# Attention and routed feed-forward on eight cores: the place of the first P V product, and VectorE masking one pair of round 2 by a minimum

## The chip, the cores and the metric

The kernel runs on the 8 cores of one Trainium2 chip. Each core takes 2 of the 16 batch rows and runs the same program on its own data, with no exchange between cores. The metric is the device time of the slowest core in microseconds. Times inside the profiled execution are counted from the start of that core's span.

## The reference, cut to what matters

```python
def _L0_xattn_ref(mask, encodings, w_in, b_in, w_out, b_out, w_ct, b_ct, local_size):
    x = jnp.transpose(mask, (0, 2, 1))
    qkv = x @ w_in.T + b_in                       # T = 256 positions, 8 heads of size 8
    scores = jnp.einsum('bqhd,bkhd->bhqk', q, k) / jnp.sqrt(jnp.asarray(d, q.dtype))
    band = jnp.abs(idx[:, None] - idx[None, :]) <= local_size      # local_size = 64
    scores = jnp.where(band[None, None], scores, neg)
    attn = jax.nn.softmax(scores, axis=-1)
    o = jnp.einsum('bhqk,bkhd->bqhd', attn, v).reshape(n, t, e)
    o = jnp.transpose(o @ w_out.T + b_out, (0, 2, 1))
    y = jax.nn.relu(o) * encodings
    return jnp.einsum('nit,io->not', y, w_ct) + b_ct[None, :, None]

x = x + _L0_xattn_ref(_layernorm(x, axis=-1), ctx_2048, ...)
x = x + _L0_ffn_ref(_layernorm(x, axis=-1), ...)   # 8 experts, the best 2 of each row, and a shared one
```

The change lies in the attention: scores, their maxima, exponentials, the band, and the product of the exponentials P with V.

## The kernel before

A core has 2 batch rows with 8 heads each, 16 heads in all, taken in four rounds of four heads (r = 0 to 3, heads g = 0 to 3). The four heads sit on four groups of 32 partitions. Because of the band, each half of 128 rows meets only 192 columns.

For every round TensorE makes the scores twice. `score` writes scores with the query on the partition into `s_ps`, one bank for each head; VectorE adds the band mask to them and takes each row's maximum (`maxima`). `score_t` writes the transposed scores (key on the partition) into `t_ps`. The eight maxima of a round are split into two bf16 parts (`max_head`, `max_rest`), turned into rows by TensorE (`turn_max`), copied to SBUF as `mrow`, and subtracted from the transposed scores by small matmuls (`less_max`, 2 partitions deep, bf16). ScalarE then takes the exponential of a pair of heads at a time into `pt` (`exp`; pair FIRST is heads 0 and 1, SECOND heads 2 and 3). The exponentials outside the band are set to 0: in rounds 0 to 2 by four `affine_select` of GpSimd for each pair, in round 3 by TensorE, which adds the mask before the exponential (`band_t`). `outputs(j)` is P V of round j, with a column of ones in V for the denominators, into a PSUM bank (`pv_bank`); VectorE turns the result (`turn_outputs`), takes the reciprocals and divides.

The order on every engine is that of the code; each engine is a queue of its own, and semaphores join them. The part around the change is the end of this pipeline on TensorE: `turn_max(2)`; then a block of eight transposed score products (two heads of round 2 and two of round 3, "the transposed block"), which in round 3 lie in the banks `s_ps[0]` and `s_ps[1]` and so wait for the maxima of heads 0 and 1 of round 3; `less_max` of both pairs of round 2; `outputs(0)` into `s_ps[2]`; `band_t(FIRST)`; `turn_max(3)`; `outputs(1)`; `less_max(3, FIRST)`; the last transposed scores with their band and subtraction; `outputs(2)` and `outputs(3)`. VectorE takes the maxima of round 3, then serves P V round by round; after the first turn of outputs it copies the `mrow` of round 3, for which `less_max(3, FIRST)` waits. After `outputs(3)` come the output projection, the second layer norm and the experts, which the change leaves alone.

Of the kernel before, what the change touches and what calls it, by code (L numbers as in the profile page):

```python
# [12 lines left out]
P = 128  # L13
# [15 lines left out]
FIRST, SECOND = (0, 1), (2, 3)  # L29
PE_BAND = ROUNDS - 1  # L30
HALVED = NE - 2
ORDER = [SHARED] + list(range(NE))
# [17 lines left out]
def build(nc, x, ctx_in, pack_early, pack_masks, pack_late, w_ffn, out):  # L50
    with ExitStack() as st:
# [3 lines left out]
        def ps(name):  # L55
# [10 lines left out]
        col = [slice(P * n, P * n + P) for n in range(2)]  # L66
        pv_bank = [s_ps[2], t_ps[0], t_ps[1], s_ps[3]]
        down_bank = [t_ps[2], t_ps[3], s_ps[2], s_ps[3]]
# [12 lines left out]
        identb = sb("identb", [P, P], BF16)  # L81
        bandb = sb("bandb", [P, 2, W], BF16)
        minus = sb("minus", [P, P], BF16)
        ones = nc.const_aps.tensor(1.0, [P, P], BF16)
# [36 lines left out]
            fill_ready minus_ready identb_ready tiny_ready stat1_done mv1_done ve1_done mhalf_ready rs1_done xn_ready  # L121
            k_done q_done k_ready q0_ready q_ready v_done v_ready bandb_ready
            s_done max_done head_ready mparts_ready mt_done mrow_ready last_mrow_ready t_done exp_done band_done
            pv_done o1_ready rden_ready o2_ready oT_ready o_done xb_ready xmid_ready y_ready x2_done
# [9 lines left out]
        def maxed(r, g):  # L134
            return G * r + g + 1
# [8 lines left out]
        def t_bank(r, g):  # L144
            return s_ps[g] if r == ROUNDS - 1 and g in FIRST else t_ps[g]

# [29 lines left out]
        def _(act):  # L176
# [24 lines left out]
            def exp(r, pair):  # L201
                act.wait_ge(S["t_done"], exped(r, pair))
                ps_all = s_all if r == ROUNDS - 1 and pair == FIRST else t_all
                act.activation(pt[:, r, pair[0]:pair[1] + 1, :, :].rearrange("p g t w -> p g (t w)"),  # L204
                               ps_all[:, pair[0]:pair[1] + 1, 0:2 * W],
                               ACT.Exp, scale=float(D) ** -0.5).then_inc(S["exp_done"], 1)
# [31 lines left out]
        def _(pool):  # L238
# [9 lines left out]
            pool.tensor_scalar(xc[:, :], xin[:, :], mv1[:, 0:1], None, ALU.subtract).then_inc(S["xc_ready"], 1)  # L248

            for r in range(ROUNDS):  # L250
                if r == PE_BAND:
                    continue
                for pair in (FIRST, SECOND):
                    pool.wait_ge(S["exp_done"], exped(r, pair))
                    for kt in range(2):
                        edge = BAND * (1 + kt)
                        low, high = pt[:, r, pair[0]:pair[1] + 1, kt, 0:edge], pt[:, r, pair[0]:pair[1] + 1, kt, edge:W]
                        pool.affine_select(out=low, in_=low, compare_op=ALU.is_ge, fill=0.0, base=BAND - BAND * kt,  # L258
                                           pattern=[[0, 2], [1, edge]], channel_multiplier=-1)
                        ins = pool.affine_select(out=high, in_=high, compare_op=ALU.is_ge, fill=0.0,  # L260
                                                 base=BAND + BAND * kt - edge, pattern=[[0, 2], [-1, W - edge]],
                                                 channel_multiplier=1)
                    ins.then_inc(S["band_done"], 1)
# [4 lines left out]
        def _(dve):  # L268
# [72 lines left out]
            max_rest(ROUNDS - 1)  # L341
            for j in range(ROUNDS):
                turn_outputs(j)
                if j == 0:
                    dve.wait_ge(S["mt_done"], ROUNDS)
                    dve.tensor_copy(mrow[:, ROUNDS - 1, :].rearrange("p (t q) -> p t q", t=2),
                                    turned(ROUNDS - 1)).then_inc(S["last_mrow_ready"], 1)
                reciprocal(j)
                divide(j)
# [116 lines left out]
        def _(pe):  # L466
# [94 lines left out]
            def outputs(j):  # L561
                b, hh = j // 2, j % 2
                if j == 0:
                    pe.wait_ge(S["v_ready"], 1)
                    pe.wait_ge(S["max_done"], maxed(last, 2))
                elif j == 1:
                    pe.wait_ge(S["exp_done"], exped(last - 1, FIRST))
                if j == PE_BAND:
                    pe.wait_ge(S["exp_done"], exped(j, SECOND))
                else:  # L570
                    pe.wait_ge(S["band_done"], 2 * (j + 1))
                for kt in range(2):
# [15 lines left out]
            for r in range(last):  # L588
# [10 lines left out]
                turn_max(r)  # L599
                if r + 1 < last:  # L600
                    less_max(r, FIRST)
            wait_scores_t(last - 1, SECOND)
            pe.wait_ge(S["max_done"], maxed(last, FIRST[1]))
            for kt in range(2):
                for g in SECOND:
                    score_t(last - 1, g, kt)
                for g in FIRST:
                    score_t(last, g, kt)
            less_max(last - 1, FIRST)
            less_max(last - 1, SECOND)  # L610
            outputs(0)
            pe.wait_ge(S["bandb_ready"], 1)
# [9 lines left out]
            outputs(3)  # L622

            for c in range(2):
                pe.matmul(o_ps[c][:, 0:P], ident, b_o.to_broadcast([P, P]), start=True, stop=False)
# [150 lines left out]
```

## Time and profile before

| what | us |
|---|---|
| median of 3 runs (lowest, highest) | 48.27 (47.3, 48.44) |
| the profiled execution, its own time | 47.34 |
| its span, slowest core (core 6) | 45.5 |
| spans of the 8 cores | 44.3 to 45.5 |

| engine | busy us | share of the span |
|---|---|---|
| TensorE matmul | 39.5 | 87% |
| TensorE weight load | 28.4 | 62% |
| VectorE | 29.8 | 65% |
| ScalarE | 15.9 | 35% |
| GpSimd | 11.1 | 24% |

The time of an execution is the span and 1.84 us around it (47.34 - 45.5). A matmul in float32 is shown as two instructions, so `outputs`, eight matmuls, is a row of 16. Ends of matmuls are modelled, so the distance between starts of groups tells more of TensorE than the durations. Of the chain that ended last 65% of the span is TensorE and 9% VectorE.

### The profile page before, as it was taken

To read this page: it belongs to the slowest core of one execution; us is meant where nothing else is said; L and a number is where in the kernel's file an instruction comes from. 1 tells how busy PE (TensorE), PEld (TensorE's weight loads), DVE (VectorE), ACT (ScalarE), POOL (GpSimd) and SP (SyncE) were. 2 spreads that over 40 slices of the span, in tenths; PEclk is the share of its full clock that TensorE was granted. 3 is DMA by queue.
4 is the path that set the end of the run, shared out by engine and by line. 5 is a ranking of instruction groups with operands and counts; after the bars stand their busy time and mean duration, and the time that the engine had idled before them with its cause. 6 is when DMAs were issued, how large, how long until landed. Compare 5 with 4: busy or idle time off the path is not lost.

```text
span 45.5 us, 1145 instructions; the slowest of 8 cores (44.3 to 45.5 us)
## 1 busy us (share of the span) xinstructions
PE 39.5 (87%) x415; PEld 28.4 (62%) x416; DVE 29.8 (65%) x153; ACT 15.9 (35%) x37; POOL 11.1 (24%) x33
## 2 busy tenths in 40 slices
PE   2999987999859968899998997899999999999500
PEld 1421194855537566574644796799999999898300
DVE  2006315199995997984943967706968989978920
ACT  3900008980037669439255000245143222102000
POOL 4900480000001995965960000050000000000000
PEclk9999999999999999999999999999999999999999
DMA  0396699899999895000000000000000000000012
GB/s 0 76 187 114 191 332 310 259 299 300 316 324 340 316 372 208 8 0 0 14 0 0 0 0 0 0 0 0 14 0 0 0 0 0 0 0 0 0 47 68
DMA packets 1444, 4.66 MB, mean 102 GB/s; under 512 B 160, under 2 KB 928, under 8 KB 1056
## 3 DMA queue, kind: packets, MB, share of 16 engines
q1 hardware_dynamic: 1296, 4.54, 33.6%
q10 hardware_dynamic: 144, 0.07, 0.5%
q8 instruction: 3, 0.05, 0.4%
q14 instruction: 1, 0.01, 0.0%
HBM read 4.47 MB, written 0.13 MB: 101 GB/s over the span
## 4 chain that ended last, share of the span: by engine, by line
PE 65%; DVE 9%; ACT 6%; DMA 6%; issue 5%; POOL 1%; DVEq 1%; ACTq 0%; POOLq 0%
PE s_ps L492 11%; PE s_ps L661 11%; PE t_ps L661 7%; DMA xin<-x 6%; PE t_ps L498 4%; PE t_ps L687 4%; PE s_ps L574 4%; PE t_ps L556 3%; PE t_ps L483 2%; DVE masked L304 2%; PE t_ps L469 2%; PE s_ps L687 2%; DVE acc L407 2%; ACT pt L204 2%; ACT mrow L199 2%
## 5 line engine op out<-in xcount | busy, mean ns | idle before, releaser
L304 DVE CUSTOM_DVE_ANT_0 masked<-s_ps,masks 128x192 f32<-128x192 f32 x32 | 9.7, 350 | 2.3 <-PE s_ps L492 2.3
L492 PE MATMUL s_ps<-k,qm 32*128 32x192 f32 x64 | 6.5, 342 | 0.6 <-ACT k L185 0.2
L469 PE MATMUL t_ps<-const-bfloat16-1.0 128*128 128x512 bf16 (+1 forms) x16 | 6.1, 537 | 0.9 <-PEq L770 0.8
L498 PE MATMUL t_ps<-qm,k 32*128 32x192 f32 x56 | 6.4, 346 | 0.1
L258 POOL TENSOR_SCALAR_AFFINE_SELECT pt<-pt 128x128 f32<-128x128 f32 (+1 forms) x12 | 4.2, 354 | 9.3 <-ACT pt L204 9.3
L204 ACT ACTIVATE pt<-t_ps 128x768 f32<-128x768 f32 x7 | 5.6, 811 | 2.4 <-PE t_ps L556 2.4
L492 PEld LDWEIGHTS s_ps<-k,qm 32*128 32x128 f32 x64 | 4.7, 184 | 2.2 <-issue 1.5
L661 PE MATMUL s_ps<-xn2T,wffn 128*128 128x128 f32 x32 | 4.8, 279 | 0.0
L661 PEld LDWEIGHTS s_ps<-xn2T,wffn 128*128 128x128 f32 x32 | 4.5, 191 | 0.5 <-issue 0.2
L469 PEld LDWEIGHTS t_ps<-const-bfloat16-1.0 128*128 128x128 bf16 x17 | 1.9, 120 | 4.4 <-issue 2.2
L498 PEld LDWEIGHTS t_ps<-qm,k 32*128 32x128 f32 x56 | 4.4, 184 | 0.3 <-issue 0.3
L260 POOL TENSOR_SCALAR_AFFINE_SELECT pt<-pt 128x256 f32<-128x256 f32 (+1 forms) x12 | 4.2, 350 | 0.0
L230 ACT ACTIVATE th<-s_ps 128x128 f32<-128x128 f32 x7 | 1.9, 276 | 5.3 <-PE s_ps L661 5.3
L661 PE MATMUL t_ps<-xn2T,wffn 128*128 128x128 f32 x24 | 3.7, 275 | 0.0
L241 POOL TENSOR_TENSOR rs<-ve,mhalf 128x1 f32<-128x1 f32 x2 | 1.1, 564 | 8.6 <-DVE ve L280 8.6
L661 PEld LDWEIGHTS t_ps<-xn2T,wffn 128*128 128x128 f32 x24 | 3.2, 192 | 0.0
L556 PE MATMUL t_ps<-mrow,minus 2*128 2x192 bf16 x28 | 2.1, 243 | 1.0 <-ACT mrow L199 1.0
L304 DVE DVE_READ_ACCUMULATOR2_ANT mx<- 128x1 f32 x32 | 2.6, 80 | 0.0
L687 PE MATMUL t_ps<-wffn,g 128*128 128x256 f32 x8 | 2.5, 390 | 0.0
L199 ACT CAST mrow<-t_ps 128x256 bf16<-128x256 f32 x3 | 1.1, 372 | 3.7 <-PE t_ps L545 3.7
L687 PE MATMUL s_ps<-wffn,g 128*128 128x256 f32 x8 | 2.2, 380 | 0.0
L374 DVE SCALAR_TENSOR_TENSOR u<-th,s_ps 128x128 f32<-128x128 f32 x7 | 2.0, 281 | 0.3 <-ACT th L230 0.3
(115 smaller groups left out, 67.7 us busy)
## 6 DMA issues: line engine op xcount, KB each, us to landing
wffn<-w_ffn SPq DMA_DIRECT2D x3, 1152.0 KB, 12.0
masks<-pack_masks SPq DMA_DIRECT2D x1, 256.0 KB, 4.8
late<-pack_late SPq DMA_DIRECT2D x1, 205.0 KB, 5.4
early<-pack_early SPq DMA_DIRECT2D x1, 197.0 KB, 3.5
xin<-x SPq DMA_DIRECT2D x1, 128.0 KB, 2.9
ctx<-ctx_in SPq DMA_DIRECT2D x1, 128.0 KB, 5.3
out<-acc ACTq DMA_DIRECT2D x1, 64.0 KB, 1.6
out<-acc SPq DMA_DIRECT2D x1, 64.0 KB, 1.6
```

The lines of the kernel that those rows point to most:

```text
L199: act.copy(mrow[:, r, :].rearrange("p (t q) -> p t q", t=2), turned(r)).then_inc(S["mrow_ready"], 1)
L204: act.activation(pt[:, r, pair[0]:pair[1] + 1, :, :].rearrange("p g t w -> p g (t w)"), ps_all[:, pair[0]:pair[1] + 1, 0:2 * W], ACT.Exp, ...
L258: pool.affine_select(out=low, in_=low, compare_op=ALU.is_ge, fill=0.0, base=BAND - BAND * kt, pattern=[[0, 2], [1, edge]], channel_multipl ...
L260: ins = pool.affine_select(out=high, in_=high, compare_op=ALU.is_ge, fill=0.0, base=BAND + BAND * kt - edge, pattern=[[0, 2], [-1, W - edge]],
L304: ins = dve.tensor_tensor_reduce(masked[:, r, g, qt, :], s_ps[g][:, W * qt:W * qt + W], band[:, qt, :], 1.0, NEG, ALU.add, ALU.max, mx[:, ...
L374: dve.scalar_tensor_tensor(out=u[:, i, :], in0=th[:, i, :], scalar=1.0, in1=hs[:, i, :] if i < RAW else hidden_slot(i)[0], op0=ALU.add, op ...
L469: pe.matmul(bank[:, 0:width], ones, ones_row[:, 0:width], start=True, stop=True)
L492: ins = pe.matmul(s_ps[g][:, W * qt:W * qt + W], qm[rows(g), r, P * qt:P * qt + P], k32[rows(g), BAND * qt:BAND * qt + W], start=True, sto ...
L498: pe.matmul(t_bank(r, g)[:, W * kt:W * kt + W], k32[rows(g), P * kt:P * kt + P], qm[rows(g), r, BAND * kt:BAND * kt + W], start=kt == 0, s ...
L556: ins = pe.matmul(t_bank(r, g)[:, W * kt:W * kt + W], minus[32 * g:32 * g + 2, :], mrow[32 * g:32 * g + 2, r, BAND * kt:BAND * kt + W], st ...
L661: return pe.matmul((h1, h3)[n], wffn[:, e, (2 * n + c) * P:(2 * n + c + 1) * P], xt[:, c, :], start=(c == 0), stop=(c == 1))
L687: pe.matmul(down_slot(i), g_[:, i, :], wffn[:, ORDER[i], 4 * P:], start=True, stop=True).then_inc(S["down_done"], 1)
```

## The change

`outputs(0)` moves ahead of the transposed block: it now stands right behind `turn_max(2)`, writes into `s_ps[0]` instead of `s_ps[2]`, and waits for the maximum of head 0 of round 3 alone. The two transposed heads of round 3 that lay in `s_ps[0]` and `s_ps[1]` now lie in `s_ps[1]` and `s_ps[2]`, so the transposed block waits for the maximum of head 2 instead of head 1. `less_max(2, FIRST)` is issued ahead of the transposed block, behind `outputs(0)`; `less_max(2, SECOND)` stays behind it.

The band of the second pair of round 2 leaves GpSimd. GpSimd makes, once, a tile `inside` (128 x 384) that holds 3e38 inside the band and 0 outside; VectorE then takes the minimum of `pt` and `inside` in one instruction over 128 x 768 elements, between its division for round 0 and its turn of the outputs of round 1. `outputs(2)` waits for it. `o_ps`, which reuses `s_ps[0]`, gets a wait for the first turn of outputs. The core of the diff:

```diff
-        pv_bank = [s_ps[2], t_ps[0], t_ps[1], s_ps[3]]
+        pv_bank = [s_ps[0], t_ps[0], t_ps[1], s_ps[3]]
...
-            return s_ps[g] if r == ROUNDS - 1 and g in FIRST else t_ps[g]
+            return s_ps[1 + g] if r == ROUNDS - 1 and g in FIRST else t_ps[g]
...
+            pool.wait_ge(S["masks_in"], 16)
+            pool.tensor_scalar(inside[:, :, :], band, -NEG, None, ALU.add).then_inc(S["inside_ready"], 1)
+
             for r in range(ROUNDS):
                 if r == PE_BAND:
                     continue
                 for pair in (FIRST, SECOND):
+                    if (r, pair) == DVE_BAND:
+                        continue
...
-            for j in range(ROUNDS):
+
+            def band_last():
+                dve.wait_ge(S["inside_ready"], 1)
+                dve.wait_ge(S["exp_done"], exped(*DVE_BAND))
+                r, (lo, hi) = DVE_BAND
+                part = pt[:, r, lo:hi + 1, :, :].rearrange("p g t w -> p g (t w)")
+                dve.tensor_tensor(part, part, inside[:, :, :].rearrange("p t w -> p (t w)").unsqueeze(1).to_broadcast([P, 2, 2 * W]),
+                                  ALU.min).then_inc(S["last_band_done"], 1)
+
+            turn_outputs(0)
+            dve.wait_ge(S["mt_done"], ROUNDS)
+            dve.tensor_copy(mrow[:, ROUNDS - 1, :].rearrange("p (t q) -> p t q", t=2),
+                            turned(ROUNDS - 1)).then_inc(S["last_mrow_ready"], 1)
+            reciprocal(0)
+            divide(0)
+            band_last()
+            for j in range(1, ROUNDS):
                 turn_outputs(j)
...
-                    pe.wait_ge(S["max_done"], maxed(last, 2))
+                    pe.wait_ge(S["max_done"], maxed(last, 0))
                 elif j == 1:
                     pe.wait_ge(S["exp_done"], exped(last - 1, FIRST))
                 if j == PE_BAND:
                     pe.wait_ge(S["exp_done"], exped(j, SECOND))
                 else:
-                    pe.wait_ge(S["band_done"], 2 * (j + 1))
+                    pe.wait_ge(S["band_done"], min(2 * (j + 1), 2 * DVE_BAND[0] + 1))
+                    if j == DVE_BAND[0]:
+                        pe.wait_ge(S["last_band_done"], 1)
...
-                if r + 1 < last:
-                    less_max(r, FIRST)
+                if r + 1 == last:
+                    outputs(0)
+                less_max(r, FIRST)
             wait_scores_t(last - 1, SECOND)
-            pe.wait_ge(S["max_done"], maxed(last, FIRST[1]))
+            pe.wait_ge(S["max_done"], maxed(last, 2))
             for kt in range(2):
                 for g in SECOND:
                     score_t(last - 1, g, kt)
                 for g in FIRST:
                     score_t(last, g, kt)
-            less_max(last - 1, FIRST)
             less_max(last - 1, SECOND)
-            outputs(0)
...
+            pe.wait_ge(S["o1_ready"], 1)
             for c in range(2):
                 pe.matmul(o_ps[c][:, 0:P], ident, b_o.to_broadcast([P, P]), start=True, stop=False)
```

On TensorE, from `turn_max(2)` (the first row, `identb,mparts`) to `turn_max(3)` (the last), the order before is this; `pt,v` is `outputs`, `mrow,minus` is `less_max`, `qm,k` the transposed block, `bandb,identb` is `band_t`:

```order
L545 MATMUL t_ps<-identb,mparts 32x128 x8
L498 MATMUL t_ps<-qm,k 128x192 x2
L498 MATMUL s_ps<-qm,k 128x192 x2
L498 MATMUL t_ps<-qm,k 128x192 x2
L498 MATMUL s_ps<-qm,k 128x192 x2
L556 MATMUL t_ps<-mrow,minus 128x192 x8
L574 MATMUL s_ps<-pt,v 32x192 x8
L524 MATMUL s_ps<-bandb,identb 128x384 x2
L545 MATMUL s_ps<-identb,mparts 32x128 x8
```

And the same stretch of TensorE in the changed kernel, whose line numbers are higher by 19 to 21:

```order
L564 MATMUL t_ps<-identb,mparts 32x128 x8
L595 MATMUL s_ps<-pt,v 32x192 x8
L575 MATMUL t_ps<-mrow,minus 128x192 x4
L517 MATMUL t_ps<-qm,k 128x192 x2
L517 MATMUL s_ps<-qm,k 128x192 x2
L517 MATMUL t_ps<-qm,k 128x192 x2
L517 MATMUL s_ps<-qm,k 128x192 x2
L575 MATMUL t_ps<-mrow,minus 128x192 x4
L543 MATMUL s_ps<-bandb,identb 128x384 x2
L564 MATMUL s_ps<-identb,mparts 32x128 x8
```

The eight `outputs(0)` matmuls went up past the block, and the eight subtractions are now four ahead of it and four behind; the number of matmuls is the same. On VectorE the changed kernel's order behind the maxima of round 3 is this (turn of outputs 0, `mrow`, reciprocal and division of round 0, the minimum, then round 1):

```order
L319 STREAM_TRANSPOSE o<-s_ps 128x256
L360 CAST mrow<-s_ps 128x256
L323 RECIPROCAL rden<-o 128x8
L327 TENSOR_TENSOR o<-o,rden 128x8x8
L355 TENSOR_TENSOR pt<-pt,inside 128x768
L319 STREAM_TRANSPOSE o<-t_ps 128x256
L323 RECIPROCAL rden<-o 128x8
L327 TENSOR_TENSOR o<-o,rden 128x8x8
```

Only the row with `pt,inside` is new there; the others stand in the order of before.

## Rows read from the trace of the kernel before

**Rows 1.** The cores: span and mean granted TensorE clock of the slowest core.
```profile
core 6: 45.5 us, clock 1.000
```

**Rows 2.** The chain that ended last: start us, us, what.
```profile
18.81 0.02 DVE mx L304
...
18.96 0.43 PE t_ps L498 x2
...
23.76 0.82 ACT pt L204
...
24.62 0.86 PE s_ps L574 x16
```

**Rows 3.** Timeline of TensorE, 16 to 24 us: start us, us, engine line op tiles.
```profile
16.33 0.34 PE L556 MATMUL t_ps<-mrow,minus 2*128 2x192 bf16 x4 [0.48 <-ACT mrow L199]
16.45 0.43 PE L498 MATMUL t_ps<-qm,k 32*128 32x192 f32 x2
...
18.52 0.29 PE L545 MATMUL t_ps<-identb,mparts 128*32 128x128 bf16 x8
...
19.69 0.38 PE L556 MATMUL t_ps<-mrow,minus 2*128 2x192 bf16 x8
19.99 0.86 PE L574 MATMUL s_ps<-pt,v 128*32 128x192 f32 x16
20.78 0.50 PE L524 MATMUL s_ps<-bandb,identb 128*128 128x384 bf16 x2
21.21 0.29 PE L545 MATMUL s_ps<-identb,mparts 128*32 128x128 bf16 x8
21.33 0.82 PE L574 MATMUL t_ps<-pt,v 128*32 128x192 f32 x16
...
23.38 0.34 PE L556 MATMUL t_ps<-mrow,minus 2*128 2x192 bf16 x4
23.65 0.86 PE L574 MATMUL t_ps<-pt,v 128*32 128x192 f32 x16
```

**Rows 4.** Timeline of VectorE, 19 to 26 us: third maximum's end, then P V.
```profile
19.29 0.08 DVE L304 DVE_READ_ACCUMULATOR2_ANT mx<- 128x1 f32 x1
...
20.18 0.20 DVE L298 TENSOR_TENSOR mparts<-mx,mparts 128x8 bf16<-128x8 f32 x1
...
21.56 0.42 DVE L346 CAST mrow<-s_ps 128x256 bf16<-128x256 f32 x1 [0.19 <-PE s_ps L545]
...
22.13 0.23 DVE L320 TENSOR_TENSOR o<-o,rden 128x64 f32<-128x64 f32 x1
...
22.99 0.32 DVE L320 TENSOR_TENSOR o<-o,rden 128x64 f32<-128x64 f32 x1
24.57 0.45 DVE L312 STREAM_TRANSPOSE o<-t_ps 128x256 f32<-128x256 f32 x1 [1.27 <-PE t_ps L574]
...
25.55 0.45 DVE L312 STREAM_TRANSPOSE o<-s_ps 128x256 f32<-128x256 f32 x1
```

**Rows 5.** Timeline of ScalarE, 18 to 22 us.
```profile
18.87 0.37 ACT L199 CAST mrow<-t_ps 128x256 bf16<-128x256 f32 x1 [0.49 <-PE t_ps L545]
20.10 1.51 ACT L204 ACTIVATE pt<-t_ps 128x768 f32<-128x768 f32 x2 [0.86 <-PE t_ps L556]
```

**Rows 6.** Timeline of GpSimd, 5 to 24 us.
```profile
5.77 0.93 POOL L248 TENSOR_SCALAR xc<-xin,mv 128x256 f32<-128x256 f32 x1 [0.55 <-DVE xn L284]
14.62 0.30 POOL L258 TENSOR_SCALAR_AFFINE_SELECT pt<-pt 128x128 f32<-128x128 f32 x1 [7.92 <-ACT pt L204]
...
20.98 0.29 POOL L258 TENSOR_SCALAR_AFFINE_SELECT pt<-pt 128x128 f32<-128x128 f32 x1 [0.92 <-ACT pt L204]
...
23.18 0.29 POOL L260 TENSOR_SCALAR_AFFINE_SELECT pt<-pt 128x128 f32<-128x128 f32 x1
```

**Rows 7.** VectorE by line and shape: instructions and count | busy us, mean ns.
```profile
L367 DVE TENSOR_TENSOR h3s<-t_ps,rsb 128x128 f32<-128x128 f32 x2 | 0.6, 281 | 0.0
L392 DVE TENSOR_TENSOR acc<-t_ps,xmid 128x256 f32<-128x256 f32 x1 | 0.4, 406 | 0.0
```

More of the change, by code:

```diff
@@ L30 @@
 PE_BAND = ROUNDS - 1
+DVE_BAND = (ROUNDS - 2, SECOND)
 HALVED = NE - 2
@@ L82, in build @@
         bandb = sb("bandb", [P, 2, W], BF16)
+        inside = sb("inside", [P, 2, W])
         minus = sb("minus", [P, P], BF16)
@@ L121, in build @@
             fill_ready minus_ready identb_ready tiny_ready stat1_done mv1_done ve1_done mhalf_ready rs1_done xn_ready
-            k_done q_done k_ready q0_ready q_ready v_done v_ready bandb_ready
-            s_done max_done head_ready mparts_ready mt_done mrow_ready last_mrow_ready t_done exp_done band_done
+            k_done q_done k_ready q0_ready q_ready v_done v_ready bandb_ready inside_ready
+            s_done max_done head_ready mparts_ready mt_done mrow_ready last_mrow_ready t_done exp_done band_done last_band_done
             pv_done o1_ready rden_ready o2_ready oT_ready o_done xb_ready xmid_ready y_ready x2_done
@@ L202, in exp @@
                 act.wait_ge(S["t_done"], exped(r, pair))
-                ps_all = s_all if r == ROUNDS - 1 and pair == FIRST else t_all
+                ps_all = s_all[:, 1:3] if r == ROUNDS - 1 and pair == FIRST else t_all[:, pair[0]:pair[1] + 1]
                 act.activation(pt[:, r, pair[0]:pair[1] + 1, :, :].rearrange("p g t w -> p g (t w)"),
-                               ps_all[:, pair[0]:pair[1] + 1, 0:2 * W],
+                               ps_all[:, :, 0:2 * W],
                                ACT.Exp, scale=float(D) ** -0.5).then_inc(S["exp_done"], 1)
@@ L341, in _ @@
             max_rest(ROUNDS - 1)
-            for j in range(ROUNDS):
+            def band_last():
[13 more added lines that the diff above has]
+            for j in range(1, ROUNDS):
                 turn_outputs(j)
[L344 to L347, printed above, removed]
                 reciprocal(j)
```

## Prediction

> **What bounds the kernel now.** I read the cores first: the slowest has a span of 45.5 us at a granted clock of 1.000, the upper of the two levels (2.4 GHz), so no term below is a matter of the clock [rows 1]. Then the chain of waits. From 18.96 us, where the transposed block starts, it stays on TensorE's queue until the subtraction behind which the last exponential starts at 23.76 us; that exponential takes 0.82 us and `outputs(3)` follows at 24.62 us [rows 2]. Third, the timelines of the engines over that stretch, for two questions: where does TensorE stand idle in it, and who else is close behind.
>
> TensorE stands idle once. `turn_max(2)` starts at 18.52 us and the transposed block only at 18.96 us [rows 2, 3], because that block overwrites a bank that VectorE reads until the maximum of head 1 of round 3 is out at 18.83 us (18.81 and 0.02) [rows 2]. Where the work behind a turn waits for nothing, it follows much sooner: `outputs(1)` starts 0.12 us behind the start of `turn_max(3)` (21.21 to 21.33) [rows 3]. So there is a hole of 0.44 - 0.12 = 0.32 us. Work that may go there, and that has to be done before 23.76 us anyway, shortens the chain by at most this much.
>
> **Part 1, `outputs(0)` into the hole.** The P V of round 0 needs the band of round 0, done by GpSimd well before: it began that round at 14.62 us and takes up round 2 at 20.98 us [rows 6]. It needs V, and the bank `s_ps[0]`, free with the maximum of head 0, two heads before the third. So it starts at 18.52 + 0.12 = 18.64 us, if it behaves as `outputs(1)` does. The rest of the sum is made of distances between starts of groups [rows 3]:
>
> - `outputs(0)` to what follows it: 20.78 - 19.99 = 0.79. That brings `less_max(2, FIRST)` to 19.43 us. Its `mrow` is ready at 18.87 + 0.37 = 19.24 us [rows 5], so it doesn't wait.
> - four subtractions to a block of scores: 16.45 - 16.33 = 0.12, so the block may start at 19.55 us. Its new wait is for the maximum of head 2, out at 19.29 + 0.08 = 19.37 us [rows 4]; at the distance that the old one showed (18.96 - 18.83 = 0.13, rows 2) the block could start at 19.50 us. That wait is hidden by 0.05 us only.
> - the block to the subtractions behind it: 19.69 - 18.96 = 0.73, so 20.28 us [rows 2, 3].
> - four subtractions to a group that uses all rows: 23.65 - 23.38 = 0.27, so `band_t(FIRST)` starts at 20.55 us [rows 3].
>
> Before, `band_t(FIRST)` started at 20.78 us, so this gives 0.23 us. That is the favourable end. The four subtractions cost a group of their own now, and the trace shows no `outputs` followed by a group of 2 partitions that waits for nothing and then by a block. If nothing of them overlapped they would cost their whole 0.34 us [rows 3] instead of 0.12, and 0.01 us would be left. I take 0.18 us, three quarters of the way to the favourable end, because the pair at 16.33 is the same two operations in the same order, only with another predecessor.
>
> **What goes along.** The 0.18 us is worth something only if all that the chain meets later moves too. `turn_max(3)` would start at 21.03 us; its input is ready at 20.18 + 0.20 = 20.38 us [rows 4]. VectorE's copy of the last `mrow` starts 0.35 us behind the start of that turn (21.56 against 21.21) with VectorE idle ahead of it [rows 3, 4]; in the new order it has its first turn of outputs behind it by then (from 20.4 us, 0.45 long), so it moves up by the same 0.18. ScalarE: the exponentials of round 2 start at 20.10 and take 1.51 for two [rows 5]. The first is now released by subtractions at 19.43 + 0.34 = 19.77 us; the second by those at 20.28 + 0.34 = 20.62 us. Both end earlier than before, the second near 21.4 instead of 21.61 us, and the scores that reuse its banks come behind 22 us. So the last exponential moves from 23.76 to about 23.58 us, and `outputs(3)` with it. Behind it is a chain of the same instructions as before.
>
> **Part 2, the minimum on VectorE.** The trace has no operation of 128 x 768 on VectorE. The nearest rows are two-input operations: 281 ns for 128 elements a partition, 406 ns for 256 [rows 7]; that is 125 ns for 128 more, and 281 + 5 x 125 = 906 ns for 768. From above I bound it by three separate ones of 256, 3 x 406 = 1.22 us; from below by nothing, as all of it may lie in idle time. I take 0.91 us, which the slope of two rows gives.
>
> Where it stands VectorE has room. Before, it did the division of round 0 from 22.13 to 22.36, round 1 until 22.99 + 0.32 = 23.31, and then stood idle for 1.27 us until `outputs(2)` came, at 24.57 us [rows 4]. The minimum goes in behind that first division (its exponentials are done by then), both ends of that stretch move by the same 0.18, and 0.91 fits into 1.27 with 0.36 us left. Queued behind it are the turn, the reciprocal and the division of round 1, for which nobody waits before `turn_back` after round 3. The other one who waits is `outputs(2)`: it starts at 23.65 us [rows 3], and the minimum would end at 22.36 + 0.91 = 23.27 us on the time axis of before, plus 0.13 for a signal as above. Covered by 0.25 us. Cost: nothing. Without cover each us of it would cost one, since rounds 2 and 3 follow with VectorE nearly full (24.57, then 25.55) [rows 4].
>
> **Part 3, GpSimd.** It loses four selections, the last of which ended at 23.18 + 0.29 = 23.47 us [rows 6]. `outputs(2)` followed at 23.65, but 0.27 us behind its subtractions, and the exponential before `outputs(3)` ends later than it does, so nothing is won. It gains the tile `inside`: 0.93 us for 256 elements [rows 6] makes 1.4 us for 384, in an idle stretch of 7.92 us [rows 6]. Cost: nothing. The extra waits on TensorE (one on the minimum, one on a turn of outputs long past) cost nothing that a row shows.
>
> The two-input rows bear on one more thing. The division of round 1 took 0.32 us while GpSimd was selecting, that of round 0 took 0.23 [rows 4]. By the page "SBUF — State Buffer" of the Trainium skill (section "Who interferes with whom") a VectorE instruction with two inputs in SBUF and a GpSimd instruction that reads SBUF exclude each other for their whole length. The one slow division agrees with it; the other began during a selection too and was not slow. What it would do is the fifth case below.
>
> **Sum.** -0.18 + 0 + 0 = -0.18 us. The profiled execution's 47.34 us becomes 47.16 us, 0.4% less. The runs shown have a median of 48.27 us, with 47.3 to 48.44 among three: the profiled execution is at their lower edge. Set against the median, the same saving gives 48.27 - 0.18 = 48.09, about 48.1 us, and that is the time I state.
>
> **The cases.**
> 1. The forecast: the hole is filled, 0.01 to 0.23 us saved, 47.1 to 47.3 us for such an execution. For it: every later wait has room. Chance 0.70.
> 2. It doesn't do what it says. The wait is only moved: the block now waits for the third maximum, 0.54 us later than for the second (19.37 against 18.83), and the margin is 0.05 us. If `outputs(0)` began when the old block did, at 18.96, less the 0.13 for a signal, the sum would end at 20.75, 0.03 earlier than before: 47.3 us, no change; with `less_max` unhidden as well 47.5 us. Against it: `outputs(1)` behind `turn_max(3)` shows no such delay. Chance 0.13.
> 3. Slower: VectorE becomes the bound at the minimum. It decides from 1.27 us on; each further us is lost whole, 1.45 us uses up the gain, and 2% more than before needs 1.27 + 0.18 + 0.95 = 2.4 us. At twice the 0.91, 1.82 us, the loss is 0.55 less 0.18: 47.7 us. For it: no row has this size, a second input that is repeated, or output over an input. Against it: the slope of the rows. Chance 0.08.
> 4. More than the forecast: the 0.27 us from the last subtractions to `outputs(2)` and the like are partly waits for GpSimd or for signals, and go too. With the whole hole of 0.32 and as much again at `outputs(2)`: 46.7 us; more than 2% needs several such. Chance 0.07.
> 5. The exclusion bites. GpSimd's eight selections of round 2 take from 20.98 to 23.47 us [rows 6], 0.31 us each; the four that remain start with the first exponential, at about 20.6, and end before 22.0 us, ahead of the minimum. If they ran late and the minimum had to wait for two of them, 0.62 us, that exceeds the 0.36 of room by 0.26: 47.4 us. Chance 0.02.
>
> **The range.** Cases 1, 2 and 5 hold 0.85 and lie between 47.1 and 47.5 us for an execution like the profiled one, or up to 48.5 us at the upper end of the runs shown. The median of a new set may fall anywhere in the spread of 1.1 us that three runs have, so the range is 47.0 to 48.6 us. About 2% is what a measurement of this kernel can tell from no change. Over 2% faster needs the far part of case 4 (0.03); over 2% slower the far part of case 3 (0.03); the rest, 0.94, is within.
>
> **What the new profile would show.** `outputs(0)` starts near 18.65 us, and the block near 19.5 with its idle time before it under 0.1 us (an idle of more, released by VectorE's maxima, is case 2). `band_t(FIRST)` starts at 20.55 to 20.65. The minimum takes 0.9 to 1.0 us from 22.1 us and the idle time ahead of the turn of round 2 falls from 1.27 to about 0.4. `outputs(2)` is released by nothing but its queue; the last exponential starts near 23.6. The prediction is wrong if the minimum takes over 1.3 us, if `outputs(2)` waits for VectorE, or if `outputs(0)` starts later than 18.8 us.

## The result, and the profile after

| | before | changed |
|---|---|---|
| runs in us | 48.27, 48.44, 47.3, 46.96 | 48.27, 48.12, 50.47, 48.31 |
| median | 47.78 | 48.29 |
| slowest core's span in the profiled execution | 45.5 | 46.4 |
| its mean granted clock | 1.000 | 0.963 |

The ratio of the comparison is 1.023, with an interval of 1.013 to 1.034: slower, by 1.3% at least; whether by 2% the interval leaves open. To read this number one has to know that the comparison leaves out executions that a program's clock disturbed, that of before it kept the two near 47.1 us, and that of the changed kernel it kept the three near 48.2 us, although each of them has one core that lost its clock for a while. The rest of this document is about this sentence.

The view of the cores, of the changed kernel, for the slowest and the fastest core (the other six are at 44.5 to 44.8 us and 1.000):

```profile
core 0: 46.4 us, clock 0.963
...
core 4: 44.2 us, clock 1.000
```

Seven cores are faster than the slowest of before [rows 1]; one is 1.6 us or more behind them. The granted clock in 40 slices, from the page:

```profile
PEclk9999999999985569999999999999999999999999
```

and the view of stretches for TensorE on core 0 (us, TensorE busy, instructions, granted clock, DMA share, GB/s):

```profile
13.00:13.60 0.60, 0.38 (x8) 1.00 1.14 323
13.60:17.00 3.40, 3.32 (x44) 0.51 0.93 330
17.00:18.00 1.00, 0.60 (x16) 0.96 0.34 118
```

The same stretch on core 4:

```profile
13.60:17.00 3.40, 2.78 (x58) 1.00 0.98 316
```

For 3.4 us core 0 was at the lower of the two levels (0.51 of 2.4 GHz) and issued 44 matmul instructions where core 4 issued 58. From `turn_max(0)` to `turn_max(2)` it took 7.14 us; the cores at full clock took 5.94. This loss of 1.20 us, less the 0.24 us that the new order saves (below), is the 0.9 us by which core 0 exceeds the slowest core of before (46.4 against 45.5), to within 0.1 us. It ended at 17 us, and the first instruction that the change moved on TensorE came at 19.72 us. What the change did is in the timeline of TensorE on core 0, behind that stretch (columns as in [rows 3]):

```profile
19.59 0.29 PE L564 MATMUL t_ps<-identb,mparts 128*32 128x128 bf16 x8
19.72 0.82 PE L595 MATMUL s_ps<-pt,v 128*32 128x192 f32 x16
20.47 0.34 PE L575 MATMUL t_ps<-mrow,minus 2*128 2x192 bf16 x4
20.59 0.43 PE L517 MATMUL t_ps<-qm,k 32*128 32x192 f32 x2
...
21.31 0.36 PE L575 MATMUL t_ps<-mrow,minus 2*128 2x192 bf16 x4
21.61 0.50 PE L543 MATMUL s_ps<-bandb,identb 128*128 128x384 bf16 x2
22.03 0.29 PE L564 MATMUL s_ps<-identb,mparts 128*32 128x128 bf16 x8
...
24.20 0.34 PE L575 MATMUL t_ps<-mrow,minus 2*128 2x192 bf16 x4
24.47 0.86 PE L595 MATMUL t_ps<-pt,v 128*32 128x192 f32 x16
```

`outputs(0)` follows the turn by 0.13 us. From `turn_max(2)` to `band_t(FIRST)` it is 21.61 - 19.59 = 2.02 us against 20.78 - 18.52 = 2.26 before [rows 3]: 0.24 us saved. Neither the block nor `less_max(2, FIRST)` waits. From `turn_max(3)` to the subtraction ahead of the last exponential it is 2.17 us, as before (23.38 - 21.21) [rows 3]. VectorE on core 0:

```profile
22.95 0.23 DVE L327 TENSOR_TENSOR o<-o,rden 128x64 f32<-128x64 f32 x1
23.10 0.95 DVE L355 TENSOR_TENSOR pt<-pt,inside 128x768 f32<-128x768 f32 x1
23.96 0.45 DVE L319 STREAM_TRANSPOSE o<-t_ps 128x256 f32<-128x256 f32 x1
...
24.68 0.23 DVE L327 TENSOR_TENSOR o<-o,rden 128x64 f32<-128x64 f32 x1
25.40 0.45 DVE L319 STREAM_TRANSPOSE o<-t_ps 128x256 f32<-128x256 f32 x1 [0.49 <-PE t_ps L595]
```

The minimum takes 0.95 us, and the idle time that followed fell from 1.27 us [rows 4] to 0.49. GpSimd on core 0 makes its tile early and is done with round 2 before the minimum starts:

```profile
6.25 1.17 POOL L253 TENSOR_SCALAR inside<-masks 128x384 f32<-128x384 f32 x1
...
21.73 0.29 POOL L265 TENSOR_SCALAR_AFFINE_SELECT pt<-pt 128x128 f32<-128x128 f32 x1 [0.61 <-ACT pt L206]
...
22.69 0.29 POOL L267 TENSOR_SCALAR_AFFINE_SELECT pt<-pt 128x128 f32<-128x128 f32 x1
```

So the schedule did what the prediction said, and the time went the other way. Two theories. **A, chance:** the clock falls on one core or another of every one of these kernels, and the slowest core sets the time. **B, cause:** a part of the change provokes the fall; only the tile `inside` stands ahead of 14 us.

### The profile page after: what moved, and what is told of

Same layout as the page of the kernel before. It is cut to its first block, busy times and chain, and to the rows that moved or that the text cites. A ratio compares the mean times of both kernels' runs of the same rounds, so it can differ in the third digit from the quotient of the medians.

```text
span 46.4 us, 1146 instructions; the slowest of 8 cores (44.2 to 46.4 us)
## 1 busy us (share of the span) xinstructions
PE 40.8 (88%) x416; PEld 29.9 (64%) x416; DVE 30.8 (66%) x154; ACT 16.1 (35%) x37; POOL 11.0 (24%) x30
## 4 chain that ended last, share of the span: by engine, by line
PE 82%; ACT 5%; issue 3%; DVE 3%; DVEq 1%
PE s_ps L511 14%; PE t_ps L488 13%; PE s_ps L682 11%; PE t_ps L682 7%; PE t_ps L517 5%; PE t_ps L708 4%; PE t_ps L502 4%; PE t_ps L575 4%; PE s_ps L595 3%; PE s_ps L708 2%; PE t_ps L564 2%; DVE acc L426 2%; ACT pt L206 2%; ACT mrow L201 2%; PE t_ps L664 2%
## 5 line engine op out<-in xcount | busy, mean ns | idle before, releaser
L511 PE MATMUL s_ps<-k,qm 32*128 32x192 f32 x64 | 7.7, 387 | 0.6 <-ACT k L187 0.2
L517 PE MATMUL t_ps<-qm,k 32*128 32x192 f32 x56 | 7.5, 402 | 0.0
L511 PEld LDWEIGHTS s_ps<-k,qm 32*128 32x128 f32 x64 | 5.5, 212 | 2.0 <-issue 1.3
L265 POOL TENSOR_SCALAR_AFFINE_SELECT pt<-pt 128x128 f32<-128x128 f32 (+1 forms) x10 | 3.5, 350 | 9.3 <-ACT pt L206 9.3
L517 PEld LDWEIGHTS t_ps<-qm,k 32*128 32x128 f32 x56 | 5.3, 215 | 0.0
L267 POOL TENSOR_SCALAR_AFFINE_SELECT pt<-pt 128x256 f32<-128x256 f32 (+1 forms) x10 | 3.5, 349 | 0.0
L575 PE MATMUL t_ps<-mrow,minus 2*128 2x192 bf16 x28 | 2.6, 261 | 1.0 <-ACT mrow L201 1.0
L575 PEld LDWEIGHTS t_ps<-mrow,minus 2*128 2x128 bf16 x28 | 1.2, 100 | 2.3 <-ACT mrow L201 1.7
```

Source lines behind the costliest of these rows:

```text
L511: ins = pe.matmul(s_ps[g][:, W * qt:W * qt + W], qm[rows(g), r, P * qt:P * qt + P], k32[rows(g), BAND * qt:BAND * qt + W], start=True, sto ...
L517: pe.matmul(t_bank(r, g)[:, W * kt:W * kt + W], k32[rows(g), P * kt:P * kt + P], qm[rows(g), r, BAND * kt:BAND * kt + W], start=kt == 0, s ...
L575: ins = pe.matmul(t_bank(r, g)[:, W * kt:W * kt + W], minus[32 * g:32 * g + 2, :], mrow[32 * g:32 * g + 2, r, BAND * kt:BAND * kt + W], st ...
```

## The experiments

### The two kernels again, and each part alone

`c1_before` and `c2_both` are the two kernels without an edit. `c3_order_only` is the changed kernel with all bands of rounds 0 to 2 on GpSimd:

```diff
-            pool.tensor_scalar(inside[:, :, :], band, -NEG, None, ALU.add).then_inc(S["inside_ready"], 1)
...
-                    if (r, pair) == DVE_BAND:
-                        continue
...
-            band_last()
...
-                    pe.wait_ge(S["band_done"], min(2 * (j + 1), 2 * DVE_BAND[0] + 1))
-                    if j == DVE_BAND[0]:
-                        pe.wait_ge(S["last_band_done"], 1)
+                    pe.wait_ge(S["band_done"], 2 * (j + 1))
```

`c4_min_only` is the kernel before with those same lines added, the wait of `outputs(2)` for the minimum among them.

> The kernel before, unchanged, as a control. Theory A (chance): a stretch of about 3 us at half clock falls on one or another of the 8 cores of any of these kernels, ahead of everything that the change moves, and the slowest core then sets the time. Then this kernel too shows cores with a mean clock near 0.963 and spans near 46.3 us in a good part of its executions, and its ratio to before is 1.00 within 1%. Theory B (cause): a part of the change provokes the half clock. Then all cores here stay at 1.000, apart from disturbed executions, and no time is at 48.1 us or above without such a core.

> The changed kernel, unchanged, beside its controls on the same chip. Theory A: as many cores near 0.963 as in the kernel before, and a ratio of 0.99 to 1.00, since each core alone should be 0.24 us (0.5%) shorter. Theory B: in nearly every execution one core or more near 0.963, a time near 48.2 us and a ratio of 1.02.

> The new order on TensorE and the new banks alone; GpSimd does all bands of rounds 0 to 2, no tile inside, no minimum. Both theories: the distance from turn_max(2) to turn_max(3) is 2.44 us as in the changed kernel (2.68 before), the time 0.2 us (0.4%) under before if no core loses its clock. Theory B in its form with the tile inside as the cause (the only new instruction ahead of 14 us): no half clock here, ratio 0.995. Theory A: half clock as often as in the others.

> The minimum on VectorE and the tile inside on GpSimd alone, in the old order of TensorE. Expected of the schedule: the minimum takes 0.95 us in idle time of VectorE, the distance from turn_max(2) to turn_max(3) stays at 2.68 us, ratio 1.00. Theory B with the tile inside as the cause: a core near 0.963 in nearly every execution, ratio 1.02. Theory A: as often as in the others.

Of every execution the span and the clock of each core are known, so one can count those in which some core's mean clock was at or below 0.963, the value of core 0 above. Such a core is called fallen from here on:

| kernel | executions | with such a core | median us |
|---|---|---|---|
| before (first set of comparisons) | 29 | 17 | 48.18 |
| c1_before | 12 | 5 | 47.29 |
| c2_both | 14 | 7 | 47.97 |
| c3_order_only | 6 | 2 | 47.0 |
| c4_min_only | 12 | 7 | 48.34 |

Theory B falls: the kernel before has such a core in 22 of 41 executions, more than half, without the tile and without the new order, and the kernel with the tile alone (7 of 12) and the changed one (7 of 14) have no clear excess. The ratios to before are 0.995 (0.992 to 0.998) for the kernel before against itself, 0.997 (0.992 to 1.003) for the changed kernel, 0.991 (0.987 to 0.994) for the order alone and 0.997 (0.990 to 1.004) for the minimum alone. The control misses 1 by 0.5%, so no whole-time ratio of this kernel resolves a saving of that size; the 1.023 of the first comparison didn't come again. The medians are a mixture of two heaps: in `c1_before` the executions without such a core lie at 46.88 to 47.36 us, those with one at 48.12 to 48.30.

One execution of `c2_both` fits neither heap by its clock: 48.51 us, with one core at 46.5 us and a reading of 1.000. Two of `e2_both_fill_hold` below are like it (48.54 and 50.34 us, one core each at 46.7 and 48.4), and the kernel before has such a core as well (46.8 us at 1.000, in an execution of 50.56 us beside a fallen core). Every other core with a reading above 0.964 took 46.1 us or less. None of the four was profiled. Their spans are those of fallen cores, so the clock may have fallen unseen by the reading; another cause isn't excluded.

The distances in the traces resolve it. From `turn_max(2)` to `turn_max(3)` it is 2.68 or 2.69 us on all 8 cores of the profiled kernel before, and 2.44 us on 6 of 8 cores of the changed one (the other two are told of below). In `c3_order_only` it is 2.44 on 5 of 8 cores, in `c4_min_only` 2.68 or 2.69 on 6 of 8. From `turn_max(3)` on, up to the output projection, all of them take 5.68 or 5.69 us. So the order is worth 0.24 us on a core, and the minimum nothing in these distances. The two turns on core 0 of `c3_order_only` and on core 0 of `c4_min_only`:

```profile
17.59 0.29 PE L558 MATMUL t_ps<-identb,mparts 128*32 128x128 bf16 x8
...
20.03 0.29 PE L558 MATMUL s_ps<-identb,mparts 128*32 128x128 bf16 x8
```

```profile
17.61 0.30 PE L559 MATMUL t_ps<-identb,mparts 128*32 128x128 bf16 x8
...
20.29 0.29 PE L559 MATMUL s_ps<-identb,mparts 128*32 128x128 bf16 x8
```

The mean span of those cores that kept their clock (0.995 or more) agrees for the order: 44.84 us in `c1_before`, 44.82 in `c4_min_only`, 44.60 in `c3_order_only`; in `c2_both` it is 44.72, where half of the 0.24 us shows.

### What lets the clock fall

On the two profiled cores that lost it (core 0 of the changed kernel, core 7 of `c2_both`) it fell at 13.5 to 13.7 us, 0.45 to 0.5 us behind the end of the wait of 0.48 us for the first `mrow`. Both had also been late to get the upper clock at the start. The weight loads of the query and key projection at 5 to 7 us, of core 0 of the changed kernel (ns min/median/max):

```profile
L502 PEld LDWEIGHTS t_ps<-xn,early x8: 215/333/337, 5.4 to 6.8; 128*128 128x128 f32 x8
```

and of its core 4:

```profile
L502 PEld LDWEIGHTS t_ps<-xn,early x8: 186/192/192, 5.1 to 5.9; 128*128 128x128 f32 x8
```

The median of 333 ns against 192 suggests that core 0 did this work at the lower clock, though its granted clock reads 1.00 there. Core 4 of the kernel before, with nearly as slow a projection (median 311 ns), kept the clock later, and core 5 of `d4_before_less` below, with a median of 192 ns, lost it for the longest time, so this doesn't decide. The page "TensorE: Matmul & The Clock Gate" of the Trainium skill (Part 1) says that the activity monitor runs free, without regard to when a kernel starts, so that the moment of the change of clock differs from run to run. The trace agrees in that cores with the same instructions differ; it doesn't show why they do.

Three kernels put two filler matmuls of 512 columns into that wait, one takes two away from a row of five ahead of round 1:

```diff
                 turn_max(r)
+                if r == 0:
+                    keep_warm(2, t_ps[3])
```

```diff
-        WARM_X, WARM_STAT, WARM_ROOT, WARM_MAX = 7, 2, 1, 5
+        WARM_X, WARM_STAT, WARM_ROOT, WARM_MAX = 7, 2, 1, 3
```

> The kernel before with two 512-column filler matmuls behind turn_max(0), where TensorE waits 0.48 us for mrow. On the cores that lost their clock it fell at 13.5 to 13.7 us, right behind that wait, and came back at about 17 us. Theory A (chance, and this wait is what lets the clock fall): no or almost no core at 0.963 in the undisturbed executions, median near 47.2 us instead of 48.2, no execution near 48.2 us. If the wait has nothing to do with it: a core at 0.963 in about half of the executions as before, time unchanged. The fillers fit into the wait, so the distances from turn_max(0) to turn_max(1) stay at 2.97 us.

> The changed kernel with the same two fillers. Theory A: as for the kernel before with fillers, no core at 0.963; and since the clock no longer decides, the median is 0.24 us under that of the kernel before with fillers, near 46.95 us (ratio to the kernel before with fillers 0.995). Theory B (the change provokes the half clock): cores at 0.963 remain here and not there.

> The new order alone, with fillers. If the minimum on VectorE costs nothing: the same time as the changed kernel with fillers, within 0.1 us. If the two parts collide (cores of the order-only kernel had a mean span of 44.60 us against 44.72 to 44.83 in the changed kernel): 0.1 to 0.2 us less than it.

> The kernel before with 3 filler matmuls instead of 5 ahead of round 1 (at 9.4 us), so that TensorE stands idle some 0.43 us more there. Theory A: the clock falls on more cores and in nearly every execution, a median of 48.2 us or more, with none of the changed code in it. If the fall of the clock has nothing to do with how busy TensorE is ahead of it: as often as in the kernel before.

| kernel | executions | with a core at or below 0.963 | median us | highest us |
|---|---|---|---|---|
| before (second set of comparisons) | 29 | 15 | 48.13 | 52.12 |
| d1_before_fill | 12 | 0 | 47.18 | 47.55 |
| d2_both_fill | 12 | 0 | 47.19 | 47.74 |
| d3_order_fill | 12 | 0 | 47.10 | 47.55 |
| d4_before_less | 4 | 4 | 50.09 | 52.12 |

The fillers end the falls, in both kernels, and take 0.95 us off the median of the kernel before. They fit into the idle time of TensorE in that wait: on core 1 of `d1_before_fill` the last filler reaches up to the subtraction, which has no idle time ahead of it,

```profile
11.83 0.38 PE L469 MATMUL t_ps<-const-bfloat16-1.0 128*128 128x512 bf16 x1
12.15 0.34 PE L556 MATMUL t_ps<-mrow,minus 2*128 2x192 bf16 x4
```

and `turn_max(0)` and `turn_max(1)` stay 2.97 us apart on all cores. They aren't free all the same: the cores of `d1_before_fill` have a mean span of 45.02 us, those of the kernel before beside it that kept their clock 44.86. These 0.17 us are about what the late packet of the next section can explain, which cost the profiled cores of `d1_before_fill` 0.23 us on the mean and those of the two profiled kernels before 0.03. Against an execution without a fall the fillers win nothing.

Fewer fillers point the other way. Core 2 of `d4_before_less` waits ahead of round 1,

```profile
10.27 0.92 PE L492 MATMUL s_ps<-k,qm 32*128 32x192 f32 x8 [0.51 <-DVE mx L304]
```

and in that execution two cores lost the clock, core 5 from 12.9 to 26.4 us:

```profile
core 2: 46.5 us, clock 0.963
...
core 5: 49.9 us, clock 0.863
```

This kernel has nothing of the change in it and 0.4 us more idle time at 10 us, and its median is 2 us higher. It has only 4 executions: at the rate of the kernel before (15 of 29) all four would show a fall one time in 14. 8 of its 32 cores fell, against 24 of 232. So it supports what the fillers show, that idle time of TensorE ahead of 13.6 us makes the fall likely, and doesn't prove it by itself. Which core falls in which execution isn't explained by any run.

The second expectation for `d2_both_fill` missed: with the clock out of the way it should have been 0.24 us under `d1_before_fill`, and the medians are the same. The mean span of its cores is lower, by 45.02 - 44.79 = 0.23 us; the slowest core's isn't. For `d3_order_fill` the first case came out: its median is 0.09 us from that of `d2_both_fill`, its mean span 0.04 (44.83 against 44.79).

### What takes the saving back on some cores

Six cores of the changed kernel take 2.44 us from turn to turn, core 5 takes 2.54 and core 6 takes 2.82. The time is lost in one place, at `band_t(FIRST)` or a little ahead of it, and nothing in the program is waited for. Core 6 of the changed kernel:

```profile
19.78 0.48 PE L543 MATMUL s_ps<-bandb,identb 128*128 128x384 bf16 x2 [0.33 <-issue]
```

The kernel before has it too (`c1_before`: 2.77 and 3.05 on two cores), with the fillers it is more frequent and longer. Core 6 of `d2_both_fill`:

```profile
19.42 0.28 PE L575 MATMUL t_ps<-mrow,minus 2*128 2x192 bf16 x2
20.65 0.26 PE L575 MATMUL t_ps<-mrow,minus 2*128 2x192 bf16 x2 [0.96 <-issue]
```

The DMA view of this core for 18 to 19 us has what may have come late, one packet of 16 KB on an instruction queue behind the last of the expert weights (queue: packets, MB, share):

```profile
q1 hardware_dynamic: 10, 0.06, 13.2%
q8 instruction: 1, 0.02, 6.0%
```

It landed at 19.4 us here; on core 7, which lost nothing, at 18.1. The traces without fillers bear this out core by core. Of the 24 cores of the changed kernel, `c2_both` and `c3_order_only`, the 8 on which the packet landed 0.68 to 1.18 us behind the start of `turn_max(2)` lost 0.12 to 0.39 us, and the 16 on which it landed 0.49 us behind it or earlier lost nothing. Four kernels move the weights out of its way: the group with the shared expert goes first, and the group needed last is held until round 2's P V is done.

```diff
-            for n, (lo, hi) in enumerate(WGROUPS):
+            for n in (2, 0, 1):
+                lo, hi = WGROUPS[n]
+                if n == 1:
+                    sp.wait_ge(S["pv_done"], 3)
```

> The kernel before with the two fillers, and the expert weights loaded in another order: the group with the shared expert first, and the group of experts 3 to 5 held back until P V of round 2 is done (about 24 us). Question: some cores stand idle at band_t(FIRST), by 0.04 to 1.1 us, in every kernel with or without the change; the instruction packet of 16 KB that lands at 17.5 to 19.4 us, among the last weight packets, was late on just these cores. Theory C (fetching instructions behind the weight loads): the packet lands earlier and turn_max(2) to band_t(FIRST) is 2.26 us on all 8 cores; mean span of the cores 0.1 to 0.2 us under the 45.02 us of the same kernel without the hold. If the idle has another cause: it stays on some cores, span unchanged.

> The changed kernel with fillers and the held weights. Theory C: turn_max(2) to band_t(FIRST) 2.01 us on all 8 cores (it was 2.01 to 3.14 without the hold, mean 2.34), mean span of the cores near 44.55 us against 44.79, and a difference to the kernel before with fillers and hold of 0.24 us (0.5%) in span. Fastest kernel so far, near 46.8 us. Without theory C: as the changed kernel with fillers, 47.2 us.

> The new order alone, with fillers and held weights. If the minimum on VectorE is worth nothing and costs nothing: the same as the changed kernel with fillers and hold, within 0.05 us of mean span. If GpSimd's selections were what outputs(2) waits for in the new order, or the minimum gets in VectorE's way, they differ by 0.1 us or more.

> The changed kernel with held weights and without fillers. Theory A: the clock falls on a core near 13.6 us as often as without the hold, in about half of the executions, with median between 47 and 48.2 us. If the load traffic rather than TensorE's idle time were what lets the clock fall: no core at 0.963, since less is on the queues at 13.6 us. Theory C: no idle time at band_t(FIRST) in the cores at full clock.

| kernel | executions | with a core at or below 0.963 | median us | turn_max(2) to band_t(FIRST), all 8 cores |
|---|---|---|---|---|
| before (third set) | 35 | 22 | 48.2 | |
| e1_before_fill_hold | 12 | 1 | 47.33 | 2.25 to 2.26 |
| e2_both_fill_hold | 12 | 0 | 47.13 | 2.01 |
| e3_order_fill_hold | 12 | 0 | 47.0 | 2.00 to 2.01 |
| e4_both_hold | 12 | 6 | 47.67 | 2.01 |

The last column is as expected to 0.01 us on 32 of 32 cores. The spans fell short of the expectations: 44.95 us for `e1_before_fill_hold`, 0.07 us under the kernel without the hold where 0.1 to 0.2 was expected, and 44.73 us with a median of 47.13 for `e2_both_fill_hold`, where 44.55 and 46.8 were. In `d2_both_fill` it had been 2.01 to 3.14, above 2.3 on four cores. Core 6 of `e2_both_fill_hold`, with the DMA view of 13.3 to 14.4 us, where the packet now lies:

```profile
18.93 0.36 PE L578 MATMUL t_ps<-mrow,minus 2*128 2x192 bf16 x4
19.22 0.50 PE L546 MATMUL s_ps<-bandb,identb 128*128 128x384 bf16 x2
```

```profile
q1 hardware_dynamic: 31, 0.21, 45.8%
q8 instruction: 1, 0.02, 5.9%
```

So this idle time comes from a packet of instructions that arrives behind the weights. That the packet is TensorE's follows from TensorE being the engine that stands idle; the profile doesn't name the engine of the queue. The page "Runtime: NRT & Kernel Launch" of the Trainium skill (section "Instruction fetch mechanics") says that each engine's instruction memory is refilled in blocks of 16 KiB through a DMA queue of its own, at a cost that is mostly hidden. The size agrees with the packet (0.02 MB as rounded). Hidden it was on most cores, and cost up to 1.1 us where the weights were in its way.

`e4_both_hold` separates the two effects. Without fillers the clock falls in 6 of 12 executions as before, although the traffic behind 13.6 us is lighter (123 GB/s on its core 2 from 13.6 to 15 us, 270 on core 0 of `c2_both`); the hold removes the late instructions and not the falls, the fillers the falls and not the late instructions. The fillers don't end all of them with the hold in place: one execution of `e1_before_fill_hold` did have falls, on four cores of one die at 0.891 to 0.946, so with fillers and hold the count is 1 of 36, and the two executions of `e2_both_fill_hold` named above may belong to it.

The whole time is less clean. The mean span of the cores is 44.95 us for e1, 44.73 for e2 and 44.58 for e3: 0.22 and 0.37 us for the order, against 0.24 in the distances. The medians fall by 0.20 and 0.33. By its own terms the expectation for e3 (within 0.05 us of e2) missed: it is under e2 by 0.15 us of span. No distance explains this. Between `turn_max(0)` and the output projection the profiled executions of the two agree within 0.01 us, and behind the projection e3 took longer, by 0.09 us on the mean (18.76 against 18.67). It may lie ahead of them, where the arrival of `x` and the first clock change move `turn_max(0)` by up to 1 us from core to core, or be chance, or be a cost of the minimum that these traces don't hold. The two executions of e2 at 48.54 and 50.34 us, told of above, are part of it: without them e2 has a mean span of 44.69 us, 0.26 under e1 and 0.11 over e3, and a median of 47.04. The comparison with the kernel before on the same chip gives e3 a ratio of 0.993 (0.987 to 1.000); the medians of all executions are 47.0 and 48.2 us. It has the lowest median with fillers, and owes 0.87 us of the 1.2 to fillers and hold (the 47.33 us of e1).

## Why the prediction was wrong

- **"No term below is a matter of the clock."** This is the step that failed. It was read off one execution in which all 8 cores had 1.000 [rows 1]. It put the clock at nothing, without a reason for the other executions. Over half the executions of the kernel before (54 of 93 in the three sets) have a core that loses the upper clock, and that costs such a core 1.20 us (core 0 of the changed kernel), five times the saving that was being worked out. The chip's time is that of the slowest of 8 cores, so it is enough that it happens to one.
- **The spread of the three runs** was stated (47.3 to 48.44) and used as width of the range, but not explained. Two heaps 1.1 us apart are not a spread; they said that something with a fixed price happens in some runs and not in others. Setting -0.18 against their median gave 48.1 us, and the new median was 48.29, which is the heap with a fallen core again. That the stated time came within 0.2 us is luck: the saving of 0.24 us and the rate of the falls have nothing to do with each other.
- **The chances.** Over 2% slower got 0.03, and only through a minimum that takes too long. A comparison of 4 against 4 executions from two such heaps can differ by 2% for no reason: all four of the changed kernel had a fallen core, and they were set against 46.96 and 47.3 us of the kernel before, times that no execution with such a core reached in any set (the lowest was 47.89). The repeat of 14 executions gave 0.997.
- **Part 1, the hole.** Right in mechanism, in the favourable direction off in size: 0.24 us measured, 0.18 taken, 0.23 worked out as the end. The term that was mis-sized is that of the four subtractions to the block: 0.12 us (20.47 to 20.59), as in the pair of [rows 3], where the sum took 0.05 us more, a quarter of the way from 0.12 to 0.34.
- **The margin of 0.05 us** for the third maximum held: on core 0 the block follows its subtractions by 0.12 us, without a wait, and `turn_max(2)` to `band_t(FIRST)` is 2.00 to 2.02 us on every core of the new order that the late packet spared. Case 2 did not happen.
- **Part 2, the minimum.** 0.95 us where 0.91 was taken. The page "VectorE: DVE Perf Modes" of the Trainium skill (section "The TRN2 errata — SBUF-src ops pay a fixed extra latency per instruction") gives (N + 151) / 0.96 ns for a float32 two-input addition; for a minimum of 768 elements that makes an estimate of 957 ns, and the trace's 0.95 us agrees. It lay in idle time as said, and the minimum alone changes no distance. Case 3 did not happen.
- **Part 3, GpSimd.** `inside` took 1.17 us where 1.4 was taken, in idle time. Case 5 did not happen: the last selection ends at 22.98 us and the minimum starts at 23.10. The division of round 1, which took 0.32 us beside a selection before [rows 4], takes 0.23 now that none runs beside it. In `c3_order_only`, where GpSimd selects beside it again, it takes 0.33 (core 0).
- **What goes along.** Held for the instructions, all of which moved by 0.24 us. Not seen was the late packet of instructions. It was in the kernel before too, and costs the changed kernel 0.09 us a core (the excess over 2.01 us at `band_t(FIRST)`, averaged over the 16 cores of two traces) against 0.03 before. An earlier TensorE reaches the missing instructions earlier: in the old order a packet that landed 0.78 us behind `turn_max(2)` still cost nothing (`c1_before`, core 4), in the new one 0.68 us cost 0.12 (`c3_order_only`, core 7).

## What to carry to other kernels

Where the time is that of the slowest of several cores, look at the clock of every core in every execution before working out tenths of a microsecond; a bimodal set of times means that something with a fixed price happens or not, and its rate has to be compared, not the medians of four. Filler matmuls in a wait of TensorE can be worth more than the wait, where the wait lets the clock fall; where it doesn't fall they can cost something. For a change of 0.5%, distances between the same two points on all 8 cores settle in one trace what it does to the schedule, which a dozen timed executions didn't.

## What the runs showed of the hardware

- On one of 8 cores with the same instructions the granted clock fell to half for 3.4 us at about 13.6 us, behind a wait of 0.48 us. With that wait filled some core fell in 0 of 36 executions without the hold and in 1 of 36 with it (3 if the two unexplained long executions were falls), against 54 of 93 of the kernel before; with 0.4 us more idle time ahead of it, in 4 of 4.
- Early in the program the granted clock read 1.00 while 128-column weight loads took 333 ns in place of 192. In the trace of the kernel before the eleven 512-column fillers at the start took 4.55 us and five at 8.25 us took 1.25 (core 0, 0.41 and 0.25 us each), at a reading of 1.00 in both. There durations tell more than the reading.
- A 16 KB packet of instructions that landed at 17.5 to 19.4 us, behind weights, cost some cores up to 1.1 us of idle time on TensorE. With the weights held back it landed by 16.2 us, and the cost was gone on all 32 profiled cores.
